# Earlier stacking transfers for the first queries and keys, values projected last, and an earlier load for the modulation

## The diff under test

The stacking transfers of the first query halves and of the keys are ordered by part and wait each for the semaphore of its own part, where before all six waited for the low part. The values are projected after all four query and key pairs, into banks 0 and 1 again; the columns of the mask beside the values are written by ScalarE after the keys. The first score matmuls wait for query item 4 and no longer for the values' eviction. The three loads for `ada1` are issued ahead of the transfers of the second query group. The flag's maximum is taken over 32-bit words instead of bytes, and VectorE reads the flag two items later.

```diff
@@ -86,6 +86,7 @@
         ots = view(r_ots, 0, [2, S])
         wa1s = view(r_ots, 0, [KC, C])
         mrow8 = r_ots[0:1, 1024:1536].bitcast(U8).rearrange("p (b s) -> p b s", b=NB)
+        mrow32 = r_ots[0:1, 1024:1536].bitcast(I32).rearrange("p (b s) -> p b s", b=NB)
         ones = r_ots[0:1, 1536:2048].bitcast(BF16)
         r_attn = sb("r_attn", [P, 4608], F32)
         attn = view(r_attn, 0, [4, S])
@@ -216,10 +217,10 @@
         STEPS = UNITS * CHUNKS
 
 
-        ITEMS = [("q", 0, 0, 0), ("q", 0, 0, 1), ("k", 0), ("k", 1), ("v", 0), ("v", 1), ("q", 0, 1, 0), ("q", 0, 1, 1),
+        ITEMS = [("q", 0, 0, 0), ("q", 0, 0, 1), ("k", 0), ("k", 1), ("q", 0, 1, 0), ("q", 0, 1, 1), ("v", 0), ("v", 1),
                  ("q", 1, 0, 0), ("q", 1, 0, 1), ("q", 1, 1, 0), ("q", 1, 1, 1)]
         SPLITS = [it for it in ITEMS if it[0] != "v"]
-        bank_of = {it: n % 8 for n, it in enumerate(ITEMS)}
+        bank_of = dict(zip(ITEMS, (0, 1, 2, 3, 4, 7, 0, 1, 0, 1, 2, 3)))
         ITEMS_FIRST = 6
         WEIGHTS_AT = 33
         PROJECT_AT = STEPS - 12
@@ -506,23 +507,26 @@
                                  qsp[:, (2 * b + c) % 3, Q_PARTS[n], :]).then_inc(q_dma[2 * b + c], 16)
 
             def stack_q_half(half, signal):
-                sp.wait_ge(lo_done, SPLITS.index(("q", 0, 0, half)) + 1)
                 at = slice(BLK * half, BLK * (half + 1))
-                for n in range(PRODUCTS):
-                    sp.dma_start(qst[n:ONE_ROW:PRODUCTS, 0:HC, at], qsp[:, 0, Q_PARTS[n], at]).then_inc(signal, 16)
+                for part, ready in enumerate((hi_done, mid_done, lo_done)):
+                    sp.wait_ge(ready, SPLITS.index(("q", 0, 0, half)) + 1)
+                    for n in range(PRODUCTS):
+                        if Q_PARTS[n] == part:
+                            sp.dma_start(qst[n:ONE_ROW:PRODUCTS, 0:HC, at], qsp[:, 0, part, at]).then_inc(signal, 16)
 
             def one_rows(heads):
                 sp.dma_start(qst[ONE_ROW:ONE_ROW + 1, heads, :].rearrange("o h (k t) -> o (h k) t", t=BLK),
                              ones[0:1, None, 0:BLK].to_broadcast([1, 2 * (heads.stop - heads.start), BLK])).then_inc(rows_dma, 16)
 
-            def k_rows(c, signal):
+            def k_rows(c, signal, part_ready=lambda part: None):
                 for n, part in enumerate(K_PARTS):
+                    part_ready(part)
                     sp.dma_start(kst[n:ONE_ROW:PRODUCTS, HC * c:HC * (c + 1), :, :],
                                  ksp[:, c, part, :].rearrange("p (b t) -> p b t", b=NB)).then_inc(signal, 16)
 
             def stack_k(c):
-                sp.wait_ge(lo_done, SPLITS.index(("k", c)) + 1)
-                k_rows(c, k_dma[c])
+                n = SPLITS.index(("k", c)) + 1
+                k_rows(c, k_dma[c], lambda part: sp.wait_ge((hi_done, mid_done, lo_done)[part], n))
 
             one_rows(slice(0, HC))
             for row in range(MAX_ROW, ROWS):
@@ -531,11 +535,11 @@
             stack_q_half(0, q_half)
             stack_k(0)
             stack_q_half(1, q_dma[0])
-            stack_q(0, 1, range(PRODUCTS))
-            one_rows(slice(HC, UNITS * 4))
             sp.dma_start(cTs[:, :, :], cT.rearrange("(k p) b -> p k b", p=P)).then_inc(ada_loaded, 16)
             sp.dma_start(wa1s[:, :, :], wa1.rearrange("(k p) n -> p k n", p=P)).then_inc(ada_loaded, 16)
             sp.dma_start(ba1s[:, :], ba1).then_inc(ada_loaded, 16)
+            stack_q(0, 1, range(PRODUCTS))
+            one_rows(slice(HC, UNITS * 4))
             stack_k(1)
 
             def load_modulation():
@@ -828,9 +832,11 @@
 
                 if k == 0:
                     pe.wait_ge(rest_done, SPLITS.index(ITEMS[n - 8]) + 1)
+                    if n < 10:
+                        pe.wait_ge(v_evac, KT * (n - 7))
                 _, b, c, half = ITEMS[n]
                 pe.wait_ge(x_loaded[2 * b + half], 16)
-                last = nc.tensor.matmul(PS[:, n % 8, :], wqkvs[:, k, P * c:P * (c + 1)],
+                last = nc.tensor.matmul(PS[:, bank_of[ITEMS[n]], :], wqkvs[:, k, P * c:P * (c + 1)],
                                         xTs[:, k, b * S + half * BLK:b * S + (half + 1) * BLK], start=k == 0, stop=k == KC - 1)
                 if k == KC - 1:
                     last.then_inc(proj_done, 1)
@@ -838,9 +844,10 @@
             def item(n):
                 it = ITEMS[n]
                 pe.wait_ge(w_loaded["qkv".index(it[0])], 16)
-                bank = PS[:, n, :]
+                bank = PS[:, bank_of[it], :]
                 if it[0] == "v":
                     b = it[1]
+                    pe.wait_ge(rest_done, SPLITS.index(ITEMS[b]) + 1)
                     for kt in range(KT):
                         for k in range(KC):
                             last = nc.tensor.matmul(bank[:, kt * C:(kt + 1) * C], keys[:, k, b, P * kt:P * (kt + 1)],
@@ -869,7 +876,7 @@
 
             def ada1():
                 pe.wait_ge(ada_loaded, 16 * 3)
-                pe.wait_ge(rest_done, SPLITS.index(ITEMS[7]) + 1)
+                pe.wait_ge(rest_done, SPLITS.index(ITEMS[5]) + 1)
                 for m in range(KC):
                     for k in range(KC):
                         last = nc.tensor.matmul(PS[:, 7, NB * m:NB * (m + 1)], wa1s[:, k, P * m:P * (m + 1)],
@@ -920,8 +927,7 @@
 
                 what, u, *rest_ = USES[n]
                 if n == 0:
-                    pe.wait_ge(v_evac, NB * KT)
-                    pe.wait_ge(rest_done, SPLITS.index(ITEMS[6]) + 1)
+                    pe.wait_ge(rest_done, SPLITS.index(ITEMS[4]) + 1)
                     pe.wait_ge(rows_dma, 96)
                 if n >= 3:
                     pe.wait_ge(red_done, n - 2)
@@ -1117,12 +1123,7 @@
                 if it[0] == "v":
                     b = it[1]
                     act.wait_ge(v_done, b + 1)
-                    act.wait_ge(consts, 3)
                     for kt in range(KT):
-
-                        col = maskc[:, b, QT - KT + kt:QT - KT + kt + 1]
-                        nc.scalar.copy(vaug[:, 4 * b:4 * (b + 1), kt, :, D:2 * D],
-                                       col[:, :, None, None].to_broadcast([P, 4, 4, D]))
                         nc.scalar.activation(vaug[:, 4 * b:4 * (b + 1), kt, :, 0:D],
                                              PS[:, bank_of[it], C * kt:C * (kt + 1)].rearrange("p (g i d) -> p g i d", i=4, d=D),
                                              ACT.Copy, scale=maskc[:, b, QT - KT + kt:QT - KT + kt + 1]).then_inc(v_evac, 1)
@@ -1137,9 +1138,17 @@
                 act.wait_ge(dve_step, 1)
                 nc.scalar.activation(sil[:, 1, :], sil[:, 0, :], ACT.Exp, scale=-1.0).then_inc(sil_exp, 1)
 
-            from_bank(0)
-            for n in range(1, 8):
+            def mask_columns(b):
+                act.wait_ge(consts, 3)
+                for kt in range(KT):
+                    col = maskc[:, b, QT - KT + kt:QT - KT + kt + 1]
+                    nc.scalar.copy(vaug[:, 4 * b:4 * (b + 1), kt, :, D:2 * D],
+                                   col[:, :, None, None].to_broadcast([P, 4, 4, D]))
+
+            for n in range(8):
                 from_bank(n)
+                if n in (2, 3):
+                    mask_columns(n - 2)
             flag_of_act = ctx.enter_context(nc.scalar.register("act_flag"))
             act.wait_ge(consts, 5)
             act.reg_load(flag_of_act, flag[0:1, 0:1])
@@ -1256,7 +1265,7 @@
 
             def set_flag():
 
-                nc.vector.tensor_reduce(flagf[0:1, :], mrow8[0:1, :, 0:S - KEYS_FAST], AX.XY, ALU.max).then_inc(flag_step, 1)
+                nc.vector.tensor_reduce(flagf[0:1, :], mrow32[0:1, :, 0:(S - KEYS_FAST) // 4], AX.XY, ALU.max).then_inc(flag_step, 1)
                 dve.wait_ge(flag_step, 1)
                 nc.vector.tensor_copy(flag[0:1, :], flagf[0:1, :]).then_inc(consts, 1)
 
@@ -1315,6 +1324,7 @@
                     masks()
                 if n == 3:
                     set_flag()
+                if n == 5:
                     flag_of_dve = ctx.enter_context(nc.vector.register("dve_flag"))
                     dve.wait_ge(consts, 5)
                     dve.reg_load(flag_of_dve, flag[0:1, 0:1])
```

## The program it belongs to

```python
ada = silu(c @ ada1_w + ada1_b) @ ada2_w + ada2_b
shift_msa, scale_msa, gate_msa, shift_mlp, scale_mlp, gate_mlp = jnp.split(ada, 6, axis=1)
attn_out = _attention(x, node_mask, qkv_w, proj_w, proj_b)     # masked softmax, 16 heads
x = x + gate_msa[:, None, :] * _modulate(_layernorm(attn_out), shift_msa, scale_msa)
mlp_out = _mlp(x, fc1_w, fc1_b, fc2_w, fc2_b)                  # exact gelu
x = x + gate_mlp[:, None, :] * _modulate(_layernorm(mlp_out), shift_mlp, scale_mlp)
```

## The kernel as it stood

| | before |
|---|---|
| time, median (range) | 257.26 us (257.05 to 258.76) |
| the profiled execution: time, span | 256.43 us, 254.5 us |
| busy over the span: TensorE, VectorE, ScalarE, GpSimd | 93%, 72%, 53%, 29% |
| chain that ended last: TensorE, VectorE, DMA, issue, ScalarE, SyncE's queue | 65%, 16%, 5%, 4%, 4%, 3% |
| of it line 915, line 897, line 904 | 11%, 10%, 9% |
| of it the transfer to `ba1s` | 3% |
| span of the windows 0 to 22.88 us and 22.88 to 36.40 us: TensorE busy | 18.49 us of 22.88, 13.52 us of 13.52 |

### Its profile

How to read it: one execution, slowest core, us unless ns; L and a number is a source line. 1 busy time by engine, 2 the same in 40 slices (tenths; PEclk the granted TensorE clock), 3 DMA queues, 4 the chain that set the end, 5 groups by cost and what they waited for, 6 DMA issues and landing times.

```text
span 254.5 us, 3949 instructions
## 1 busy us (share of the span) xinstructions
PE 237.7 (93%) x1430; PEld 151.6 (60%) x1430; DVE 182.2 (72%) x399; ACT 133.6 (53%) x186; POOL 73.0 (29%) x89
## 2 busy tenths in 40 slices
PE   6898988999999999999999999999999999999980
PEld 1363543334433444434435388998899889988970
DVE  3366996889877989898283259603969499699774
ACT  2152234377767779999764897105911293159100
POOL 0153133101013503755773002590101702141011
PEclk9999999799999999999999999999999999999997
DMA  6987997939593847570244053040000200020121
GB/s 175 293 178 202 214 199 174 253 97 238 197 319 76 270 125 299 123 221 10 94 108 144 1 167 93 6 162 0 0 3 1 82 0 3 0 82 3 55 74 46
DMA packets 20190, 30.45 MB, mean 120 GB/s; under 512 B 4111, under 2 KB 14111, under 8 KB 20038
## 3 DMA queue, kind: packets, MB, share of 16 engines
q1 hardware_dynamic: 19876, 30.08, 42.6%
q10 hardware_dynamic: 290, 0.07, 0.1%
HBM read 15.52 MB, written 6.43 MB: 86 GB/s over the span
## 4 chain that ended last, share of the span: by engine, by line
PE 65%; DVE 16%; DMA 5%; issue 4%; ACT 4%; SPq 3%; POOL 1%; DVEq 0%; ACTq 0%; POOLq 0%
PE PS L915 11%; PE PS L897 10%; PE PS L904 9%; PE PS L1045 7%; PE PS L1047 7%; PE PS L1046 7%; PE PS L970 6%; DVE hidden_low L1388 5%; DVE y L1354 3%; DMA r_x<-in_xT 3%; DMA ba1s<-in_ba 3%; DVE stats L1340 2%; PE PS L859 2%; DVE nmax L1308 2%; ACT r_x L1154 2%
## 5 line engine op out<-in xcount | busy, mean ns | idle before, releaser
L1308 DVE TENSOR_REDUCE nmax<-PS 128x2 f32<-128x512 f32 x128 | 80.9, 685 | 11.6 <-PE PS L897 11.3
L1154 ACT ACTIVATE r_x<-PS 128x1024 f32<-128x1024 f32 x64 | 62.6, 1025 | 24.6 <-PE PS L904 23.8
L897 PE MATMUL PS<-kst,r_qst 97*128 97x256 bf16 x256 | 45.8, 277 | 2.9 <-DVE nmax L1308 1.8
L897 PEld LDWEIGHTS PS<-kst,r_qst 97*128 97x128 bf16 x256 | 21.2, 98 | 45.8 <-DVE nmax L1308 30.0
L904 PE MATMUL PS<-r_qst,kst 100*128 100x512 bf16 x128 | 38.2, 386 | 0.3 <-DVE r_split L1269 0.2
L1045 PE MATMUL PS<-w_high,hidden_high 128*128 128x256 f32 x128 | 36.8, 288 | 1.1 <-DVE hidden_low L1388 1.1
L1187 ACT ACTIVATE hidden<-PS,b1s 128x512 f32<-128x512 f32 x32 | 22.1, 689 | 28.9 <-PE PS L1047 26.4
L1388 DVE TENSOR_TENSOR hidden_low<-hidden,hidden_high 128x512 fp32r<-128x512 f32 x32 | 23.6, 741 | 18.0 <-ACT hidden_high L1188 17.3
L1046 PE MATMUL PS<-w_low,hidden_high 128*128 128x256 f32 x128 | 36.2, 283 | 0.0
L1047 PE MATMUL PS<-w_high,hidden_low 128*128 128x256 f32 x128 | 36.2, 283 | 0.0
L915 PE MATMUL PS<-r_x,vaug 128*32 128x512 f32 x256 | 35.2, 609 | 0.4 <-ACT r_x L1154 0.4
(11 more groups left out here) (84 smaller groups left out, 296.8 us busy)
## 6 DMA issues: line engine op xcount, KB each, us to landing
r_qst<-r_split SPq DMA_DIRECT2D x18, 256.0 KB, 4.7
attention_rows<-r_ots SPq DMA_DIRECT2D x8, 512.0 KB, 3.1
r_x<-in_xT SPq DMA_DIRECT2D x4, 512.0 KB, 7.8
x_block<-in_x SPq DMA_DIRECT2D x4, 512.0 KB, 6.5
r_split<-attention_rows SPq DMA_DIRECT2D x4, 512.0 KB, 4.9
r_split<-reciprocals SPq DMA_DIRECT2D x4, 512.0 KB, 4.5
r_qst<-r_split SPq DMA_DIRECT2D x12, 128.0 KB, 3.0
kst<-r_split SPq DMA_DIRECT2D x12, 128.0 KB, 3.9
```

The costliest lines, as they stand in the source:

```text
L897: return nc.tensor.matmul(bank, at_head(qst[0:MAX_ROW, :, P * tile:P * (tile + 1)], 16 * b + 4 * g + i), at_head(kst[0:MAX_ROW, :, b, :], ...
L1154: nc.scalar.activation(probs[:, k % 4, :, :], PS[:, 2 * slot_:2 * slot_ + 2, :], ACT.Exp, scale=float(D) ** -0.5).then_inc(signal, 1)
L1308: nc.vector.tensor_reduce(nmax[:, u % 2, 2 * pr:2 * pr + 2, qt], PS[:, 4 + n % 3, :].rearrange("p (i t) -> p i t", i=2), AX.X, ALU.max, ne ...
```

## A guess before measuring

After the first scores VectorE's maxima were taken to set the pace, with TensorE alone bounding the loop from about 46 us. Gains of 1.1 + 0.7 us and a little for smoother queues, about 2.0 us, gave 255.3 us, range 253.6 to 256.6.

## Timing with the edit

Faster: a run takes 1.4% less time than it did.

The changed kernel takes 254.25 us (median of four runs, 253.88 to 254.44), against 257.53 us (257.05 to 258.76) before, where a fourth run has joined the three of the first table: a ratio of 0.9864, 95% interval 0.9826 to 0.9901.

The account below looks back on a forecast made before the run.

Parts of the forecast that it names:

- a little for smoother queues: Small unpriced extra in the sum, beside 1.1 and 0.7 us, bringing the forecast gain to about 2.0 us.
- The wait of 0.73 us goes: At the first modulation's matmuls: loads no longer queue behind the second query group; VectorE's idle 1.82 us shrinks as much; 0.7 us.
- The first scores gain 1.1 us: After the projections: TensorE's 1.11 us wait for the last transfer of the first keys goes, and VectorE's maxima start that much sooner.
- the landing time: First keys' last transfer should land near 20.5 to 21.5 us, as queries start some 2.4 us sooner and keys about as much.
- this crowding: Slower side: earlier query transfers delay input loads or key transfers sharing their queue; first score about 1.5 us later, 258.5 us.
- The stretch at a clock of 0.61 (45.9 to 47.7 us) should remain: Low clock follows TensorE's waits at VectorE and is expected to remain; if it vanishes, another 1.3 us or so goes.
- The projections ended: Ahead of the first scores: projections still end at 21.8 us, because the same matmuls are only reordered.
- The cheaper maximum for the flag: On VectorE: saves time only where VectorE was idle anyway, so it gains nothing.
- The pace of the maxima: From the first scores to about 46 us, VectorE's maxima set the pace at about 0.69 us each.

## Review

### Why the prediction was right, and where its sum was wrong

**The outcome and its main cause.** A time of 255.3 us was forecast, within 253.6 to 256.6 us; the kernel took 254.25 us. The main cause is that the three loads for the first modulation now land before TensorE comes for them. That takes away an idle time of 0.73 us, and with it the low clock that came behind it. With everything of the change in place, but these loads issued at 33 us so that TensorE stood idle for 1.23 us, the kernel took 256.56 us, a ratio of 0.9984 (0.9936 to 1.0033) to the kernel before, against 0.9864 (0.9826 to 0.9901) for the change: no gain that can be measured.

**That the number fitted is in part luck.** The forecast took 2.0 us off: 1.1 us at the first scores, 0.7 us for the wait, and a little for smoother queues. The 1.1 us did not come, and the low clock, which was forecast to stay, went; the two errors are of about 1 us each in the profiled pair and of opposite sign. The forecast gave its largest chance, 0.62, to a time within 1% of before, and the kernel became faster by 1.36%.

**Either of two parts of the change suffices.** Moving the loads alone gave 254.44 us. Leaving them where they were, with all the rest of the change, gave 254.33 us: there the stacking transfers ahead of them start sooner, so the loads are issued 3.15 us sooner and land at 35.6 us, 1.1 us ahead of their use. The two parts do the same thing twice and do not add up. The Trainium skill, "DMA: Bandwidth & Descriptors", section "Queues, rings and completion order", states that each engine consumes the descriptors of a ring in order; the traces agree: the 1 KB load of `ba1s` took 6.6 us behind 1.5 MB of stacking transfers in the kernel before, and ahead of them 2.4 us with the loads alone moved and 4.1 us in the changed kernel.

**"The wait of 0.73 us goes": right, and low.** By the next maximum that VectorE takes behind the modulation matmuls, the two profiled executions are 1.34 us apart, of which 0.33 us were there ahead of these matmuls (the split on VectorE at 36.57 and 36.24 us). So the step brought 1.0 us, 0.73 us of it the wait. VectorE's idle time ahead of that maximum fell from 1.82 to 0.82 us, as the forecast had reasoned.

**"The first scores gain 1.1 us": wrong, 0.15 us.** Even the 0.15 us is not clear of the spread: in the traces of four kernels that stack as before the first score starts at 22.34 to 22.88 us, in three that stack as changed, with the inputs loaded in the old order, at 22.43 to 23.13 us. The issue of the transfers did move, by 2.23 us for the keys and 2.75 us for the queries; of the latter, 1.40 us are there because the first cast ended sooner (8.06 instead of 9.46 us), for which the forecast had no term and no run shows the reason. The step that failed is the landing time, taken from a queue that had slack. In the kernel before the transfer engines were busy for a share of 0.61 between 12 and 14 us and of 0.77 to 0.97 from there to 22.8 us, and the transfers into `kst` issued before 24 us landed in a median of 3.3 us. In the changed kernel the share is 1.01 to 1.11 from 12 to 22.8 us, the same median is 5.4 us, and the last key transfer took 5.41 us from 17.19 us, as the chain that ended last shows:

```profile
17.19 5.41 DMA kst<-r_split
```

With half a megabyte of inputs taken out ahead of them the key transfers landed in a median of 2.5 us, which bears this out; that kernel was no faster (254.59 us), because the inputs of the keys came later. The forecast did name this crowding, but only as a way to lose 1.5 us, to 258.5 us; what it did was to eat the gain.

**"The stretch at a clock of 0.61 (45.9 to 47.7 us) should remain": wrong, it vanished.** This was priced at 1.3 us and left out of the sum. The first products moved by 2.35 us and the maxima ahead of them by 1.34 us; most of the 1.0 us between is the clock, which was 1.00 there, and by the second group of products the gain was 2.64 us. That the low clock hangs on idle time was shown on the kernel before: with ten small filler matmuls where TensorE stood waiting, and the end of the wait for the loads no earlier, it took 255.62 us instead of 257.29 us. Five of these fillers alone, in the waits near 44 us, gave 256.53 us with a ratio of 0.9966 (0.9925 to 1.0008), which decides nothing. The two levels seen, 0.50 and 1.00, are as the Trainium skill has them in "TensorE: Matmul & The Clock Gate", part "The HAM clock gate", which says that the low level is the default and activity releases it; the runs here agree on the levels, with one pair of matmuls at 1.02 us and 1.92 us, and the fillers agree on the activity.

**What stays open about the clock.** Idle time as such doesn't decide it. The changed kernel has a wait of 1.02 us that the kernel before hasn't, just ahead of 40.75 us, and with the loads put back TensorE waited there for 1.42 us; both then have waits of 0.2 us up to about 45 us, and the clock stayed at 1.00. The kernel before fell to 0.50 behind a wait of 0.73 us and those near 44 us. So in these traces the low clock goes with an idle wait for the loads, and why other waits as long leave it at 1.00 isn't shown.

**Why the low clock counts for more than one trace shows.** In the comparison with 25 runs of the kernel before, executions with a mean clock of 0.990 to 0.992 took 255.36 to 255.84 us, and those with 0.981 or 0.982 took 257.85 to 258.87 us. The profiled execution before had 0.987. The changed kernel had 0.989 to 0.994 in each of its four runs, and their times lie within 0.6 us. So the gain has two terms, by an estimate from these medians: about 1.4 us without the clock (255.62 us with fillers, 254.25 us changed, in two comparisons), and 1.7 us and more for the clock. The forecast had most of the first, put down to the wrong place, and gave the second away.

**Right by the profile.** The projections ended at 21.96 us (18.34 + 3.62), as forecast (21.8 us), since they were only reordered. The cheaper maximum for the flag was forecast to bring nothing. No run takes it out alone, but the trace fits: it took 0.53 us instead of 1.73 us, and VectorE later stood idle for 2.84 us before the first maximum. The pace of the maxima was put at 0.69 us each, which is how long one takes; they follow each other faster (ten in 6.07 us), and no term of the sum rests on it.

### What to carry to other kernels

A short wait of TensorE can cost more than its length, because the clock may fall behind it: here keeping the clock up was worth about 1.7 us, beside a wait of 0.73 us. Not every wait does this (one of 1.42 us did not), and not in every execution, so read the mean clock of several executions before and after, and ask whether the change takes such a wait away. Issuing transfers sooner helps only as far as the queue has slack; look at the busy share of the transfer engines in the stretch into which they move, and price the landing by that. Where two edits of one change both bring the same load in ahead of its use, undo each alone and then both, or the gain is put down to the wrong one.

### What the runs showed of the hardware that was not expected

With the loads of the changed kernel issued late, a wait of 1.23 us, with TensorE busy for 0.62 us of the 1.70 us around it, was followed by a clock with means of 0.68 from 38 to 41 us, 0.50 from 41 to 42 us and 0.75 from 42 to 43 us. In the kernel before, a wait of 0.73 us and, from 43 us on, one of 0.61 us and four of 0.2 us left the clock at 1.00 until 46 us, and then at 0.50 to 0.65 until 50 us. With the loads put back behind the stacking transfers that start sooner, a wait of 1.42 us ahead of 41.55 us left the clock at 1.00 from 36 to 52 us.

Executions of one kernel differ in this: of the 25 runs of the kernel before in one comparison, 23 took 255.36 to 258.99 us at mean clocks of 0.992 down to 0.970, and the other two 259.64 and 260.19 us at 0.975 and 0.970. Where the low stretches lay in those that were not profiled isn't shown.
